# A fused feed-forward, attention, feed-forward layer: 128-row score and norm products, folded row sums, moved bias additions and feed-forward tiles

## What was changed

The second score product and the norm product run over 128 rows instead of 64: the score product takes high and low latents on both sides (adding low times low), and the lower half of sq is set to zero once. GpSimd adds the second half of the exponential sums to the first for blocks with i > 0, and TensorE sums one column range for each tile instead of two. The bias is added to a block's rows during that block's own attention, not the block before it. The first block has feed-forward tile f1 3 behind its attention, the last one has a tile of f2. VectorE empties one feed-forward bank ahead of the low keys of a tile, and at the start the bias accumulation moves behind the odd weight tile. TensorE runs 80 products of zeros first, and ScalarE one Copy.

```diff
--- before.py
+++ after.py
@@ -22,6 +22,8 @@
+WARM = 80
 BOUND = 0.125 * (1.0 + 2.0 ** -7)
@@ -33,14 +35,18 @@
-    out = [("f1", t, h) for t in range(4) for h in range(2)]
+    out = [("f1", t, h) for t in range(3) for h in range(2)]
     for n in range(NBLK):
+        if n == 0:
+            out += [("f1", 3, h) for h in range(2)]
+        if n == LAST:
+            out += [("f2", 2 * n - 2, h) for h in range(2)]
         if 1 <= n < LAST:
...
         out += [("m", 2 * n + t, h) for t in range(2) for h in range(2)]
-    out += [("f2", 2 * LAST - 2 + t, h) for t in range(4) for h in range(2)]
+    out += [("f2", 2 * LAST - 1 + t, h) for t in range(3) for h in range(2)]
     return out
@@ -107,13 +113,15 @@
         onesb = sb("onesb", 128, BF16)
+        warm = sb("warm", 128, BF16)
+        warm2 = sb("warm2", 1, F32)
         onef = sb("onef", 1, F32)
...
         l32 = sb("l32", 256, F32, 64)
-        sq = sb("sq", 256, BF16, 64)
+        sq = sb("sq", 256, BF16)
         nmx = sb("nmx", 1, F32)
@@ -139,6 +147,7 @@
         v_one = sem("constants_set")
+        v_warm = sem("zeros_set")
         v_wl = sem("weights_low_made")
@@ -178,7 +187,8 @@
         g_ac = sem("exponentials_accumulated")
-        g_ah = sem("first_columns_accumulated")
+        g_ah = sem("diagonal_columns_accumulated")
+        g_fo = sem("key_tiles_folded")
         g_bd = sem("bias_added")
@@ -313,7 +323,7 @@
                 pe.wait_ge(a_sq, n + 1)
-                pe.matmul(bank[:, 0:256], onesb[0:64, :], sq[0:64, :],
+                pe.matmul(bank[:, 0:256], onesb[:, :], sq[:, :],
                           start=True, stop=True).then_inc(p_norm, 1)
@@ -329,7 +339,7 @@
                     pe.matmul(out, x1[:, kc], x2[:, q0:256], start=True, stop=False)
-                    done = pe.matmul(out, x1[0:64, kc], x1[0:64, i * 256 + q0:(i + 1) * 256],
+                    done = pe.matmul(out, x1[:, kc], x1[:, i * 256 + q0:(i + 1) * 256],
                                      start=False, stop=True)
@@ -367,17 +377,20 @@
             def row_sums(n):
-                i = n % BPB
+                b, i = divmod(n, BPB)
                 bank = small_room(("sum", n))
-                pe.wait_ge(g_ac, pair0(n) + i + 1)
+                if i:
+                    pe.wait_ge(g_fo, b * (BPB - 1) + i)
+                else:
+                    pe.wait_ge(g_ac, pair0(n) + 1)
                 for t in range(2):
                     done = pe.matmul(bank[:, t:t + 1], acc[:, t * 128:(t + 1) * 128], onef[:, 0:1],
-                                     start=True, stop=(i == 0))
-                    if i:
-                        done = pe.matmul(bank[:, t:t + 1], acc[:, 256 + t * 128:384 + t * 128],
-                                         onef[:, 0:1], start=False, stop=True)
+                                     start=True, stop=True)
                 done.then_inc(p_sum, 1)
+            pe.wait_ge(v_warm, 1)
+            for k in range(WARM):
+                pe.matmul(prod_banks[0][:, 0:128], warm[:, :], warm[:, :], start=True, stop=True)
             for c in range(NCH):
@@ -396,7 +409,7 @@
                     product(a, c, c == 0, c == NCH - 1)
-            pe.wait_ge(v_one, 3)
+            pe.wait_ge(v_one, 4)
             pe.wait_ge(a_bh, 1)
@@ -410,8 +423,7 @@
             scores(0, 0)
-            for t in range(2, 4):
-                ffn("f1", t)
+            ffn("f1", 2)
@@ -420,10 +432,12 @@
                         ffn("f2", 2 * n - 2 + t)
-                    row_sums(n)
+                elif n == 0:
+                    ffn("f1", 3)
+                else:
+                    ffn("f2", 2 * n - 2)
+                row_sums(n)
                 behind(2 * n, 0)
-                if n == 0 or n == LAST:
-                    row_sums(n)
                 behind(2 * n, 1)
@@ -432,14 +446,16 @@
                 behind(2 * n + 1, 1)
-            for t in range(2 * LAST - 2, 2 * LAST + 2):
+            for t in range(2 * LAST - 1, 2 * LAST + 2):
                 ffn("f2", t)
...
         def _(ve):
+            ve.memset(warm[:, :], 0.0).then_inc(v_warm, 1)
             ve.memset(onesb[:, :], 1.0).then_inc(v_one, 1)
...
             ve.memset(mhalf[:, :], -0.5).then_inc(v_one, 1)
+            ve.memset(sq[64:128, :], 0.0).then_inc(v_one, 1)
@@ -562,7 +578,7 @@
                 ve.tensor_sub(lo, staging(q), hi).then_inc(v_wl, 1)
-                if q % 2 == 0:
+                if q % 2:
@@ -570,7 +586,7 @@
                         ve.wait_ge(d_bv, 16)
-                    ve.scalar_tensor_tensor(bp[:, :], staging(q), bvc[:, c:c + 1], bp[:, :],
+                    ve.scalar_tensor_tensor(bp[:, :], staging(q - 1), bvc[:, c:c + 1], bp[:, :],
                                             ALU.mult, ALU.add).then_inc(v_bacc, 1)
@@ -617,12 +633,11 @@
             low_exponentials(0, 0)
-            for t in (2, 3):
-                add_group("f1", t, 0)
-                add_group("f1", t, 1)
-                statistics(2, t)
-                normalised(t)
-                low_keys(t)
+            add_group("f1", 2, 0)
+            add_group("f1", 2, 1)
+            statistics(2, 2)
+            normalised(2)
+            low_keys(2)
@@ -651,8 +666,8 @@
                     normalised(t + 3)
+                    add_group("f2", t - 2, 1)
                     low_keys(t + 3)
-                    add_group("f2", t - 2, 1)
                     if n + 2 <= LAST:
@@ -661,7 +676,15 @@
                         first_norm(t + 5)
+                if n == LAST:
+                    add_group("f2", t - 2, 0)
+                    add_group("f2", t - 2, 1)
                 if n == 0:
+                    add_group("f1", 3, 0)
+                    add_group("f1", 3, 1)
+                    statistics(2, 3)
+                    normalised(3)
+                    low_keys(3)
                     first_norm(4)
@@ -691,6 +714,8 @@
             ac.dma_start(tri2[:, :], tri_h[:, :]).then_inc(d_tri, 16)
+            ac.wait_ge(v_warm, 1)
+            ac.activation(warm2[:, :], warm[:, 0:1], AF.Copy)
             ac.wait_ge(g_z, 1)
@@ -797,7 +822,6 @@
             high_keys(2)
-            high_keys(3)
@@ -808,6 +832,8 @@
                 high_attended(n)
+                if n == 0:
+                    high_keys(3)
                 if 1 <= n < LAST:
@@ -848,15 +874,19 @@
                         po.tensor_copy(acc[:, 0:256], e_sb[:, o:o + 256]).then_inc(g_ah, 1)
-                        po.wait_ge(g_ah, n // BPB + 1)
+                        po.wait_ge(g_ah, n + 1)
                         po.tensor_add(acc[:, 128:256], acc[:, 128:256],
...
                 elif j == i:
-                    po.tensor_add(acc[:, 0:256], acc[:, 0:256], e_sb[:, o:o + 256])
+                    po.tensor_add(acc[:, 0:256], acc[:, 0:256],
+                                  e_sb[:, o:o + 256]).then_inc(g_ah, 1)
                     po.tensor_add(acc[:, 384:512], acc[:, 384:512],
                                   e_sb[:, o + 256:o + 384]).then_inc(g_ac, 1)
+                    po.wait_ge(g_ah, n + 1)
+                    po.wait_ge(g_ac, g + 1)
+                    po.tensor_add(acc[:, 0:256], acc[:, 0:256], acc[:, 256:512]).then_inc(g_fo, 1)
                 else:
@@ -876,21 +906,24 @@
             invert(2, 2)
-            invert(2, 3)
             for n in range(NBLK):
...
                     invert(3, t - 1)
+                    add_bias(t)
                 for j in range(2, i + 1):
                     accumulate(n, j)
+                    if j == 2:
+                        add_bias(t + 1)
+                if n and i < 2:
+                    add_bias(t + 1)
+                if n == 0:
+                    invert(2, 3)
                 if 1 <= n < LAST:
...
                     invert(2, t + 3)
-                if n < LAST:
-                    add_bias(t + 2)
-                    add_bias(t + 3)
                 if n + 2 <= LAST:
@@ -963,11 +996,12 @@
             transpose(2, 2)
-            transpose(2, 3)
             for n in range(NBLK):
...
                     transpose(3, t - 1)
+                if n == 0:
+                    transpose(2, 3)
                 if 1 <= n and n + 2 <= LAST:
@@ -981,9 +1015,11 @@
                     transpose(1, t + 5)
+                if n == LAST:
+                    store(t - 2)
                 transpose(3, t)
             transpose(3, 2 * LAST + 1)
-            for t in range(2 * LAST - 2, 2 * LAST + 2):
+            for t in range(2 * LAST - 1, 2 * LAST + 2):
                 store(t)
...
```

## The computation

```python
def ffn(x, w):            # w: 1024 x 1024, only its signs are used
    return einsum('bsi,oi->bso', x, sign(w))
def attn(h):              # B, T=2048, C=1024; R=64, 16 heads of 64 share one score matrix
    latent = h @ W_basis.T                     # T x 64
    v = h @ W_v.T + b_v
    scores = latent @ latent.T / sqrt(64)      # causal mask, softmax
    return (softmax(scores) @ v) @ W_o.T + b_o
x = x + 0.5 * ffn(layernorm(x), w)
x = x + attn(layernorm(x))
x = x + 0.5 * ffn(layernorm(x), w)             # float32 in and out
```

## The kernel as it stood

| | |
|---|---|
| median of 3 runs | 2635.15 us (2634.77 to 2739.49) |
| the profiled execution, its own time | 2629.46 us |
| its span, slowest core (all: 2625.0 to 2627.9) | 2627.9 us |
| granted TensorE clock, every core | 0.998 |
| TensorE products (PE) busy | 2566.3 us, 98% |
| weight loads (PEld) busy | 1505.2 us, 57% |
| VectorE (DVE) busy | 1292.8 us, 49% |
| ScalarE (ACT) busy | 543.5 us, 21% |
| GpSimd (POOL) busy | 434.1 us, 17% |
| chain of waits | PE 96%, DVE 2%, issue 1% |

### Its profile

One profiled execution on the slowest core, in us unless ns is written; L12 is line 12 of the kernel. 1 busy time (PEld: TensorE's weight loads), 2 busy tenths in 40 slices (PEclk: granted clock), 3 DMA queues, 4 the chain that ended last, 5 costly groups with the idle time before them and its releaser, 6 DMA issues.

```text
span 2627.9 us, 43379 instructions; the slowest of 8 cores (2625.0 to 2627.9 us)
## 1 busy us (share of the span) xinstructions
PE 2566.3 (98%) x15828; PEld 1505.2 (57%) x15828; DVE 1292.8 (49%) x2079; ACT 543.5 (21%) x779; POOL 434.1 (17%) x437
## 2 busy tenths in 40 slices
PE   7989999999999999999999999999999999999999
PEld 3455555665645556556655555666564555655664
DVE  6455554435365544454355555444536554455332
ACT  4222221122111222211221221122112122221110
POOL 0111111211111111212111111111121111111210
PEclk9999999999999999999999999999999999999999
DMA  7333322133143322322225332323214432332011
GB/s 222 73 65 81 81 64 67 40 73 66 34 110 82 78 51 65 81 57 42 64 57 105 81 81 57 73 41 73 57 33 105 90 70 59 73 81 57 17 41 49
DMA packets 422783, 183.57 MB, mean 70 GB/s; under 512 B 402993, under 2 KB 403121, under 8 KB 422578
## 3 DMA queue, kind: packets, MB, share of 16 engines
q1 hardware_dynamic: 421248, 180.39, 30.3%
q10 hardware_dynamic: 1330, 0.40, 0.1%
HBM read 46.54 MB, written 33.55 MB: 30 GB/s over the span
## 4 chain that ended last, share of the span: by engine, by line
PE 96%; DVE 2%; issue 1%; DMA 0%; ACT 0%; ACTq 0%; DVEq 0%; POOL 0%; POOLq 0%
PE gb L279 33%; PE zb L360 9%; PE zb L363 9%; PE zb L365 9%; PE gb L294 9%; PE gb L295 8%; PE gb L296 8%; PE ub L332 2%; PE ub L307 2%; PE ub L331 2%; DVE x_sb L503 1%; PE zb L236 1%; PE zb L238 1%; PE zb L237 1%; DVE n L480 1%
## 5 line engine op out<-in xcount | busy, mean ns | idle before, releaser
L279 PE MATMUL gb<-sgn,t 128*128 128x512 bf16 x4096 | 895.9, 379 | 28.6 <-DVE x_sb L503 28.6
L279 PEld LDWEIGHTS gb<-sgn,t 128*128 128x128 bf16 x4096 | 397.7, 98 | 512.9 <-issue 44.8
L360 PE MATMUL zb<-ph,hst 128*128 128x256 bf16 (+1 forms) x2304 | 603.9, 267 | 0.0
L363 PE MATMUL zb<-pl,hst 128*128 128x256 bf16 (+1 forms) x2304 | 602.8, 267 | 0.0
L365 PE MATMUL zb<-ph,hst 128*128 128x256 bf16 (+1 forms) x2304 | 601.1, 267 | 0.0
L294 PE MATMUL gb<-mh,zh 128*128 128x512 bf16 x1024 | 389.2, 380 | 9.1 <-DVE zl L509 9.1
L295 PE MATMUL gb<-ml,zh 128*128 128x512 bf16 x1024 | 388.8, 380 | 0.0
L296 PE MATMUL gb<-mh,zl 128*128 128x512 bf16 x1024 | 388.8, 380 | 0.0
L834 POOL TENSOR_TENSOR rs<-ve,mhalf 128x1 f32<-128x1 f32 x192 | 115.2, 600 | 1406.3 <-DVE ve L461 1406.3
L552 DVE TENSOR_TENSOR pl<-e_sb,ph 128x512 bf16<-128x512 f32 (+1 forms) x144 | 124.1, 862 | 333.9 <-ACT ph L760 333.9
L503 DVE SCALAR_TENSOR_TENSOR x_sb<-gb,rs,x_sb 128x512 f32<-128x512 f32 x256 | 191.2, 748 | 148.1 <-PE gb L279 147.9
(11 more groups left out here) (106 smaller groups left out, 1794.4 us busy)
## 6 DMA issues: line engine op xcount, KB each, us to landing
x_sb<-x_in SPq DMA_DIRECT2D x64, 512.0 KB, 4.7
y_out<-x_sb SPq DMA_DIRECT2D x64, 512.0 KB, 3.5
x_sb<-wo_t SPq DMA_DIRECT2D x8, 512.0 KB, 7.5
x_sb<-wv_n SPq DMA_DIRECT2D x8, 512.0 KB, 8.0
x_sb<-w_t SPq DMA_DIRECT2D x8, 512.0 KB, 6.3
t<-st SPq DMA_TRANSPOSE x128, 4.3
t<-hst SPq DMA_TRANSPOSE x64, 4.3
n<-wb_t ACTq DMA_DIRECT2D x1, 256.0 KB, 11.7
```

The source lines that it names most:

```text
L279: done = pe.matmul(gb[k % 2][:, :], chunk(buf, t, c, low), sgn[:, c * C + h * 512:c * C + (h + 1) * 512], start=(low == 0 and c == 0), sto ...
L360: pe.matmul(out, keys(2 * j + kt, 0, c), ph[:, cols], start=(first and c % 2 == 0), stop=False, skip_group_check=True)
L363: pe.matmul(out, keys(2 * j + kt, 0, c), pl[:, cols], start=False, stop=False, skip_group_check=True)
```

## On the chip

Change in run time: -4.6%.

The kernel after takes 2513.89 us against 2635.15 us: ratio 0.9537, 95% interval 0.951 to 0.9565, so 4.6% or some 121 us faster. The ratio compares only the executions in which all cores kept their clock, so it differs a little from the quotient of the two medians. The profiled execution after took 2513.16 us, with a span of 2511.6 us (before: 2629.46 and 2627.9), at granted clocks of 0.997 to 0.999. The profiled execution before was some 5 us quicker than the quickest timed ones of its kernel (2634.77 and 2635.15 us), so the two traces differ by 116 us and not by 121.

A forecast was written before the change was run, and what follows sets the result against it. TensorE was taken as the bound, busy 98% of the span; 65 + 11 + 25 + 4 + 2 - 4 = 103 us saved gave 2532 us, range 2508 to 2568.

The forecast's parts named there:

- the waits for VectorE's bank addition: Feed-forward: TensorE's 28.6 us of waits in 30 places for VectorE to empty a bank, some 25 us saved.
- an allowance of 4 us: Attention: the moved bias additions now meet VectorE's low exponentials, a loss of 4 us.
- the depth of the products on TensorE: Score and norm products: about 640 depth changes, 0.10 us each, go when all are 128 rows deep, 65 us saved.
- The rival: Score products in opposite order: a 64-row product, or loading its weights, is slow in itself; no change, ratio 0.999 to 1.001.
- The row sums: Float32 row-sum products: 28 of 32 blocks lose half of 0.81 us, 11 us saved, with the fold on GpSimd.
- The start: Start of the kernel: warm products and the earlier low half save 2 us.
- The first block and the last: First output product: a feed-forward tile covers its 7.4 us wait but delays the first block's additions, net 4 us saved.

## Afterwards

### Why the prediction was right, and where it fell short

The forecast was 2532 us, 103 us less; measured were 2513.89 us, some 121 us less. The direction and the main mechanism held, and the sum was about 18 us short. Most of the 18 us lie in two terms: the waits for VectorE's bank addition, forecast some 8 us too small, and an allowance of 4 us for a loss that did not come.

**The main cause: the depth of the products on TensorE.** The prediction took from the trace that small products of 256 columns start 0.11 us apart when all are 128 rows deep, and 0.21 us apart when 64 and 128 rows alternate, counted some 640 changes of depth and forecast 65 us. With only the second score product and the norm product made 128 rows deep, the kernel before took 2567.49 instead of 2634 us, 66.6 us less (60.8 to 72.4 by the interval). The rival was that a 64-row product is slow in itself. It fell when the two products of every second key tile were put in the opposite order, without any deeper product: half of the score pairs' changes went, and 30 us with them (2604.11 us), with as many 64-row products as before. The Trainium skill, "TensorEngine Tiling (Array Packing)", Key Properties, says that a change of tiling mode drains TensorE. If a product over 64 rows counts as another mode (its records read 64*128, the others 128*128), then by that rule each change between 64 and 128 rows costs and neither depth does. The runs agree that it is the change that costs, 0.10 us each; what TensorE does in that time they do not show.

**The row sums.** The forecast was 11 us for two float32 products less in 28 of 32 blocks. With only the second half of the exponential sums added to the first on GpSimd, the kernel before took 2621.64 us, 12 us less, and the row sums' share of TensorE's time fell from 24.1 to 11.6 us. GpSimd's added work stayed hidden: no wait of TensorE was for it.

**The step that was mis-sized: the waits for VectorE's bank addition, forecast at some 25 us.** Before a feed-forward product, TensorE waited in 30 places until VectorE had emptied a bank. The feed-forward products took 33.7 us less in the trace of the whole change. Moving VectorE's addition ahead of the low keys alone gave 33 us (0.9873 of the time), and moving GpSimd's bias additions alone 36 us (2597.51 us), of which some 3 us belong to another wait in the first block, which fell from 7.4 to 4.5 us. The prediction went wrong by starting from the profile's waits, 28.6 us in all, and then taking some off. They count idle time only from the end of the last product's record; the starts are further apart than that by (33.7 - 28.6) / 30 = 0.17 us for each of 30 waits. That fits the 0.16 us by which a record of 0.38 us is longer than the usual 0.22 us between starts. The prediction also let 3.6 us of waits stand, though its own bound was clear: the addition was at most 1.3 us late, and either move brings it forward by more (3.3 us by the order alone; by the bias additions alone 2.9 us, the 1.82 and 1.04 us that two VectorE steps get shorter). And it credited the two moves together, where each is enough: with either of them alone no feed-forward wait is left. A reader who adds up the two lone gains would count some 33 us twice.

**The allowance of 4 us against the moved bias additions was not needed.** The prediction took off 4 us because the bias additions would now run beside VectorE's low exponentials during attention. The collision is real and did move, but to another step: the low exponentials stayed at 0.86 us on average, and VectorE's low half of the centred rows went from 1.28 to 1.67 us; these are its lines in the kernel before and in the kernel after (durations min, median, max in ns):

```profile
L468 DVE SCALAR_TENSOR_TENSOR st<-x_sb,mv,st x128: 1283/1285/1287, 34.1 to 2600.7; 128x1024 bf16<-128x1024 f32 x128
...
L484 DVE SCALAR_TENSOR_TENSOR st<-x_sb,mv,st x128: 1283/1285/3085, 37.1 to 2491.3; 128x1024 bf16<-128x1024 f32 x128
```

But during attention TensorE has 48 products 0.11 us apart, 5 us, for each pair of key tiles, and no wait of it stands behind VectorE's or GpSimd's work there. The Trainium skill, "SBUF — State Buffer", Who interferes with whom, says that GpSimd and some VectorE instructions hold a port pair that only one has at a time, and the other blocks for the whole instruction. The trace of the kernel before agrees: a VectorE step of 0.80 us took 2.62 us when it began 0.3 us behind a GpSimd addition of 2.35 us, so it ended 0.56 us behind that addition, as if it had stood still for most of that addition.

**The start, forecast at 2 us, gave some 2 us, which the interval does not tell from nothing.** With only the 80 products of zeros, ScalarE's Copy and the later bias accumulation the kernel before took 2632.22 us, 0.999 of its time (0.9979 to 1.0001). The first weight product starts early (11.48 us in the kernel after; 16.11 us in the trace before, and 17.1 to 21.7 us in five others with the old start), but the last one gains less: it starts at 115.9 us after, against 115.2 us in the trace before and 119.3 to 120.1 us in four of the five others. The rest is given back because the second weight tiles come late: TensorE waits for them 4.9 us, after which its clock is down. The prediction gave no working for its 2 us, so that the size came out is partly luck.

**The first block and the last, forecast at net 4 us.** A feed-forward tile was put behind the first and the last attention, to cover waits there. The traces give 9.1 us of waits for the low attended halves gone (7.4 us in the first block and 1.7 us in the last), and 3.7 + 1.1 us of new ones in the first block, for a bank addition and for a transposed tile: net 4.3 us. That is as forecast, but it was read from the traces and not run alone, and moving the bias additions alone had already taken some 3 us off the 7.4 us.

Depth 66.6, the waits for the bank addition 33, fold 12, start 2 and first and last block 4 give some 118 us, and the whole change gave 121 us (some 115 to 129 by its interval). The 3 us between them are not explained, and they are within the intervals.

### What to carry to other kernels

On a TensorE-bound kernel, look at the distance between the starts of neighbouring small products, not at busy shares: a product that could be shallower may be cheaper at full depth with zeros or spare terms in the rest, and if it must stay shallow, put shallow ones next to each other. Before taking two fixes for one wait, ask by how much the awaited step is late; either of two that clear that bound is enough. For an earlier start, check what ends the stretch, since an engine that begins sooner may wait at the second tile; and look at the start in more than one trace, as here it moved by 5 us between kernels that begin alike.

### What the runs showed of the hardware that was not expected

An early start did not save the slow stretch, it moved it. In the kernel after, TensorE started its last product of the first weight tiles at 16.44 us and the next at 21.72 us, and the 14 products from there started some 0.43 us apart, which is the pace of the 1.2 GHz level, before the 0.22 us of the 2.4 GHz level came back at 27.6 us:

```profile
16.44 0.38 PE L248 MATMUL ub<-hst 128*128 128x512 bf16 x1
21.72 0.58 PE L246 MATMUL zb<-hst 128*128 128x512 bf16 x1 [4.90 <-DVE hst L580]
...
27.22 0.57 PE L247 MATMUL gb<-hst 128*128 128x512 bf16 x1
27.63 0.38 PE L248 MATMUL gb<-hst 128*128 128x512 bf16 x1
```

The same was seen with the changes of the start alone (stretch, busy us and count of PE, PEld, DVE, ACT, POOL, then granted clock, DMA share, GB/s):

```profile
12.00:16.00 4.00, 3.96 (x19) 1.57 (x17) 0.00 (x0) 1.46 (x2) 0.00 (x0) 1.00 0.95 282
16.00:20.00 4.00, 0.00 (x0) 0.00 (x0) 1.36 (x2) 1.81 (x3) 0.00 (x0) 1.00 0.59 208
20.00:24.00 4.00, 1.67 (x5) 0.58 (x6) 4.00 (x4) 0.95 (x1) 0.00 (x0) 0.59 0.68 217
24.00:40.00 16.00, 16.00 (x67) 6.89 (x66) 14.51 (x17) 7.27 (x7) 0.55 (x1) 0.89 0.81 253
```

So some 14 x 0.21 = 3 us were paid at the half clock in the kernel after, as many as the 12 to 13 slow products at the start of the kernel before had cost. Behind the products of zeros the first real products start 0.22 us apart, though TensorE had stood for 2.7 us before them, where the first ones of the kernel before, with nothing ahead of them, start 0.43 us apart. Behind the next idle stretch, of 4.9 us, the clock was down.
